# Two layer norms' row normalisation, moved from VectorE's subtract and multiply to ScalarE's scale and shift

## The chip, the cores and the metric

The kernel runs on one core of a Trainium2 chip. The metric is the device time of one execution in microseconds. Before the change it is 1503.35 us, the median of 3 runs (1502.75 to 1503.53).

## What is computed

Two transformer layers on 32 sequences of 256 tokens with 128 features, in fp32. The first layer is attention with 16 heads of 8 and a causal mask, then a mixture of 16 experts; the second is a long convolution and a mixture of 8. Only the first layer's attention, and the layer norm behind it, are touched:

```python
def _layernorm(x, axis=-1, eps=1e-05):
    m = jnp.mean(x, axis=axis, keepdims=True)
    v = jnp.var(x, axis=axis, keepdims=True)
    return (x - m) / jnp.sqrt(v + eps)
...
x = x + _L0_attn_ref(_layernorm(x, axis=-1), L0_attn_W_qkv, L0_attn_b_qkv, L0_attn_W_o, L0_attn_b_o)
x = x + _L0_ffn_ref(_layernorm(x, axis=-1), L0_ffn_w_router, L0_ffn_gate_up_proj, ...)
```

The kernel before writes a row as (x - m) * r, where r is 1 / sqrt(v + eps). The kernel with the change writes it as x * r + s, where s = -m * r.

## The kernel before

The attention stage is a software pipeline over the 32 sequences, written out engine by engine. Each engine has its own program (`tensor_program`, `scalar_program`, `vector_program`, `gpsimd_program`, `sync_program`), and the programs meet through semaphores only, so each engine works strictly in the order in which its program is written. An iteration `c` handles several sequences at once, each at another step: sequence c+3 is normalised and projected to Q and K (lag A), c+2 is loaded in stacked form (L), c+1 gets its scores and their row maxima (B), c its exponentials and weighted sums (C), c-1 its output projection and second layer norm's statistics (E), c-2 its second normalisation and router logits (R). Iterations 4 to 27 are a hardware loop with three iterations in its body; those around it are written out. Every iteration is cut into 12 units `i`, and a side job (a transpose, a copy, a normalisation) is hung on a fixed unit.

What the steps of the prediction touch, per iteration:

- GpSimd (POOL) starts with `inverse_deviation(0)`: line 585 and line 588 turn the variances of sequence c+3 into `ln_rstd`. Then it masks the exponentials (`cut`, line 598, four groups of two instructions; a group waits for its exponentials), adds the output bias (line 630), splits Q and K into three bf16 parts (`split`, lines 611, 613, 615, 617), and between them does `inverse_deviation(1)` for the second layer norm. The two last splits end an iteration, so the first layer norm's `ln_rstd` of the next iteration comes after them.
- VectorE (DVE) normalises at unit 1 (line 517, `xn2`, sequence c-2, two instructions of 128x128) and at unit 2 (line 526, `xn1`, sequence c+3, two instructions), ahead of the row maximum of the same unit (line 569). Behind them stand the attention's division (lines 534 and 536, unit 3) and the copy of the router's logits (lines 543 and 544, unit 6).
- ScalarE (ACT) does at unit 0 an exponential (line 438), at unit 1 a copy of the attention's output (line 430) and an exponential, at unit 2 a copy of the transposed row maxima (line 425, `shiftT`) and an exponential, at unit 3 two copies of the transposed `xn2` (lines 450 and 451, `xT` and `xn2T`) and an exponential, and so on; at unit 8 the bias add of Q and K (lines 470 and 471), then the exponential of unit 8.
- TensorE (PE) at unit 2 transposes the row maxima (line 273), at unit 3 transposes `xn2` (line 357) and then the attention's output in two sets of four (line 365). These side jobs share two PSUM banks in turn: the first set of four waits until ACT has copied `shiftT`, the second until ACT has copied `xn2T`. At unit 6 it transposes `xn1` (line 388), into the bank that DVE's line 544 empties. Lines 294 and 315 are the scores, line 333 the weighted sums.
- SyncE (SP) issues the DMAs: the shift rows go out at line 203 and back into `Qs` at line 205, the stacked loads at lines 233 and 236, the second norm's rows to a table at line 244, the split parts at lines 250 to 253.

Of the kernel before, what the change touches and what calls it, by code (L numbers as in the profile page):

```python
# [4 lines left out]
F32 = mybir.dt.float32  # L5
BF16 = mybir.dt.bfloat16
I32 = mybir.dt.int32
ALU = mybir.AluOpType
ACT = mybir.ActivationFunctionType
AX = mybir.AxisListType  # L10

P = 128
D = 128
NB, T = 32, 256
NT = NB * T // P
TPB = T // P
# [21 lines left out]
def attention_phase(nc, ctx, env):  # L38
# [10 lines left out]
    sb, ps, sem = env.sb, env.ps, env.sem  # L49
    X, xT, logits0 = env.X, env.xT, env.logits0  # L50
# [4 lines left out]
    ln_mv = sb(ctx, "ln_mv", [P, 2, TPB, 2], F32)  # L55
    ln_var = sb(ctx, "ln_var", [P, 2, TPB], F32)
    ln_rstd = sb(ctx, "ln_rstd", [P, 2, TPB], F32)
    xn1 = sb(ctx, "xn1", [P, TPB, D], F32)
    xn1T = sb(ctx, "xn1T", [P, NBUF, T], F32)
    qk = sb(ctx, "qk", [P, 2, T], F32)  # L60
# [12 lines left out]
    xn2 = sb(ctx, "xn2", [P, TPB, ROW], F32)  # L73
# [16 lines left out]
    ln1_stat = sem(ctx, "ln1_stat")  # L90
    ln1_var = sem(ctx, "ln1_var")
    ln1_rstd = sem(ctx, "ln1_rstd")
    ln1_out = sem(ctx, "ln1_out")
    bo_added = sem(ctx, "bo_added")
    split_step = sem(ctx, "split_step")
# [10 lines left out]
    ln2_rstd = sem(ctx, "ln2_rstd")  # L106
    ln2_out = sem(ctx, "ln2_out")
# [11 lines left out]
    table_out = env.table0_out  # L119


    A, L, B, C, E, R = 3, 2, 1, 0, -1, -2
# [4 lines left out]
    def iterations(eng, body):  # L127
        for it in range(FIRST, LOOP0):
            body(0, it)
        with eng.Fori(0, LOOPS) as j:  # L130
            for u in range(NBUF):
                body(j, LOOP0 + u)
        for it in range(LOOP0 + NBUF * LOOPS, LAST):
            body(0, it)

    def on(j, c, lag):

        return not isinstance(j, int) or 0 <= c + lag < NB

    def seq(j, c, lag):  # L140

        b = c + lag
        return NBUF * j + b, b % NBUF, j + b // NBUF

    def need(eng, s, value):

        if not isinstance(value, int) or value > 0:
            eng.wait_ge(s, value)
# [15 lines left out]
    def side_use(j, c, name):  # L164

        at = [n for n, _ in SIDE].index(name)
        bank = at % 2
        mine = [(n, lag) for i, (n, lag) in enumerate(SIDE) if i % 2 == bank]
        before = sum(0 <= it + lag < NB for it in range(FIRST, c) for _, lag in mine)
        for n, lag in mine:  # L170
            if n == name:
                break
            before += 0 <= c + lag < NB
        return bank, before + j * (NBUF * len(mine))

    def side_data(eng, j, c, name):

        bank, before = side_use(j, c, name)
        wait_alone(eng, side_drained[bank], before + 1)

    def side_full(eng, j, c, name):

        bank, before = side_use(j, c, name)
        eng.wait_ge(side_filled[bank], before + 1)
        return side[bank], side_drained[bank]
# [8 lines left out]
    scale = float(DH) ** -0.5  # L194
# [221 lines left out]
    def scalar_program(act):  # L416
        nc.scalar.preload_act_table(ACT.Exp)
        env.weights_wait(act)

        def copy_shift(j, c, lag, half):  # L420
            b, p, n = seq(j, c, lag)
            src, drained = side_full(act, j, c, f"shift{half}")
            if on(j, c, lag - 1):
                act.wait_ge(shift_out[half], 16 * b)
            nc.scalar.activation(shiftT[:, half, :], src[0:HALF, 0:T], ACT.Copy).then_inc(drained, 1)

        def copy_outputs(j, c, lag, g):
            b, p, n = seq(j, c, lag)
            act.wait_ge(pv_done, NG * b + g + 1)
            nc.scalar.activation(OT[:, p, g, :], o_bank[:, 0:T], ACT.Copy).then_inc(o_drained, 1)  # L430

        def exponentials(j, c, i):
            b, p, n = seq(j, c, C)
            g, part = divmod(i, 3)
            act.wait_ge(st_filled, UNITS * b + i + 1)
            if part == 0:
                need(act, pv_done, NG * (b - 1) + g + 1)
            nc.scalar.activation(probs[g][:, part * 512:(part + 1) * 512], st_bank[i % ST_BANKS][:, :], ACT.Exp,  # L438
                                 scale=scale).then_inc(exp_done, 1)

        def iteration(j, c):
            for i in range(UNITS):
                if i == 1 and on(j, c, E):
                    copy_outputs(j, c, E, NG - 1)
                if i == 2 and on(j, c, C):
                    copy_shift(j, c, C, 1)
                if i == 3 and on(j, c, R):
                    b, p, n = seq(j, c, R)
                    src, drained = side_full(act, j, c, "x2T")
                    nc.scalar.activation(xT[:, bass.ds(b * T, T)], src[:, 0:T], ACT.Copy)  # L450
                    nc.scalar.activation(xn2T[:, :], src[:, 0:T], ACT.Copy).then_inc(drained, 1)
                if i == 5 and on(j, c, E):
                    src, drained = side_full(act, j, c, "onT")
                    nc.scalar.activation(OnT[:, :], src[:, 0:T], ACT.Copy).then_inc(drained, 1)
                if i == 6 and on(j, c, A):
                    b, p, n = seq(j, c, A)
                    src, drained = side_full(act, j, c, "x1T")
                    nc.scalar.activation(xn1T[:, p, :], src[:, 0:T], ACT.Copy).then_inc(drained, 1)
                if i == 7 and on(j, c, B):
                    copy_shift(j, c, B, 0)  # L460
                if i == 7 and on(j, c, R):
                    b, p, n = seq(j, c, R)
                    side_data(act, j, c, "logits")
                    nc.scalar.activation(decay[:, 0, :], env.best0[:, bass.ds(2 * b, TPB)], ACT.Exp, scale=-1.0
                                         ).then_inc(decay_done, 1)
                if i == 8 and on(j, c, A):
                    b, p, n = seq(j, c, A)
                    src, drained = side_full(act, j, c, "qk")
                    need(act, split_step, 4 * b)
                    nc.scalar.activation(qk[:, 0, :], src[:, 0:T], ACT.Identity, bias=w.bq[:, 0:1])  # L470
                    nc.scalar.activation(qk[:, 1, :], src[:, T:2 * T], ACT.Identity,
                                         bias=w.bk[:, 0:1]).then_inc(drained, 1)
                if on(j, c, C):
                    exponentials(j, c, i)
                if i in (5, 8, 11) and on(j, c, C):
                    copy_outputs(j, c, C, (i - 5) // 3)
        iterations(act, iteration)


# [10 lines left out]
    def vector_program(dve):  # L490
        env.weights_wait(dve)

        def iteration(j, c):
            for i in range(UNITS):
                if i == 0 and on(j, c, B):
                    b, p, n = seq(j, c, B)
# [5 lines left out]
                if i == 0 and on(j, c, A):  # L502
                    b, p, n = seq(j, c, A)
# [6 lines left out]
                    for t in range(TPB):  # L510
                        nc.vector.bn_aggr(ln_mv[:, 0, t, :], ln_stats[:, 0, t, :]).then_inc(ln1_stat, 1)
                if i == 1 and on(j, c, R):
                    b, p, n = seq(j, c, R)
                    dve.wait_ge(ln2_rstd, b + 1)
                    need(dve, table_out, 16 * b)
                    for t in range(TPB):
                        nc.vector.tensor_scalar(xn2[:, t, 0:D], X[:, 2 * b + t, :], ln_mv[:, 1, t, 0:1],
                                                ln_rstd[:, 1, t:t + 1], ALU.subtract, ALU.mult
                                                ).then_inc(ln2_out, 1)
                if i == 2 and on(j, c, A):  # L520
                    b, p, n = seq(j, c, A)
                    dve.wait_ge(ln1_rstd, b + 1)
                    if on(j, c, A - 1):
                        side_full(dve, j, c - 1, "x1T")
                    for t in range(TPB):
                        nc.vector.tensor_scalar(xn1[:, t, :], X[:, 2 * b + t, :], ln_mv[:, 0, t, 0:1],
                                                ln_rstd[:, 0, t:t + 1], ALU.subtract, ALU.mult
                                                ).then_inc(ln1_out, 1)
                if i == 3 and on(j, c, E):
                    b, p, n = seq(j, c, E)  # L530
                    for t in range(TPB):
# [7 lines left out]
                if i == 6 and on(j, c, R):  # L539
                    b, p, n = seq(j, c, R)  # L540
# [5 lines left out]
                if i == 8 and on(j, c, R):  # L546
                    b, p, n = seq(j, c, R)
# [4 lines left out]
                if i == 10 and on(j, c, E):  # L552
                    b, p, n = seq(j, c, E)
# [11 lines left out]
                if on(j, c, B):  # L565
                    b, p, n = seq(j, c, B)
                    t, h0, nh = unit_heads(i)
# [1479 lines left out]
```

## Time and profile before

| what | value |
|---|---|
| median of 3 runs | 1503.35 us (1502.75 to 1503.53) |
| the profiled execution: span from first to last instruction (the profile lists no other time for it) | 1505.5 us |
| busy share of the span: PE, DVE, ACT, POOL | 81%, 66%, 43%, 48% |
| mean granted TensorE clock, share of full speed | 0.920 |
| stretch of the attention loop, 65 to 600 us: PE, DVE, ACT, POOL busy | 473.8, 398.7, 346.5, 327.8 us |

The profile is of one execution, taken by the hardware profiler. Times in its rows are microseconds from the start of the span. An idle gap in square brackets in front of an instruction is put down to whatever ended last before it.

### The profile page before, as it was taken

What the parts mean: (1) busy time and instruction counts of PE and PEld (TensorE: products, weight loads), DVE (VectorE), ACT (ScalarE), POOL (GpSimd) and SP (SyncE); (2) the same over time, 40 slices, a digit from 0 to 9 for tenths busy, and PEclk for the clock granted to TensorE, in tenths of its full rate; (3) what the DMA queues carried; (4) which work ended last, traced back from release to release, by engine and by line L of the source; (5) the groups of instructions that cost most, each with busy time, mean ns of one, the idle gap of its engine ahead of it and who ended that gap; (6) DMA issues with size and microseconds to landing.
All of it is one profiled execution on the core that took longest, in us unless ns stands there. A gap on an engine that the chain in (4) does not pass through costs nothing. (4 is left out here: it accounts for less than half of the span.)

```text
span 1505.5 us, 34425 instructions
## 1 busy us (share of the span) xinstructions
PE 1222.3 (81%) x9718; PEld 900.2 (60%) x9719; DVE 990.3 (66%) x2849; ACT 649.0 (43%) x1495; POOL 729.1 (48%) x947
## 2 busy tenths in 40 slices
PE   1698888888888889699899967988886268999871
PEld 1466666666666666366566635766665167888640
DVE  3577677777777776666366635688865595677533
ACT  0366666666666667111244412434452103555310
POOL 4466566666666664001255447654321005555476
PEclk9999999999999999799999968899998557999996
DMA  8544444344443441500133311011000002235315
GB/s 200 124 110 109 113 106 104 104 102 110 114 111 104 103 114 45 218 39 11 26 78 82 73 40 29 20 44 37 16 15 15 29 0 53 73 81 75 60 52 154
DMA packets 114050, 116.39 MB, mean 77 GB/s; under 512 B 18352, under 2 KB 101824, under 8 KB 108960
## 3 DMA queue, kind: packets, MB, share of 16 engines
q1 hardware_dynamic: 104448, 95.66, 23.9%
q0 software_dynamic: 9536, 19.90, 7.0%
q8 instruction: 35, 0.57, 0.2%
q14 instruction: 31, 0.25, 0.1%
HBM read 72.89 MB, written 41.05 MB: 76 GB/s over the span
## 5 line engine op out<-in xcount | busy, mean ns | idle before, releaser
L569 DVE TENSOR_REDUCE neg_max<-s 128x2 f32<-128x512 f32 (+1 forms) x384 | 254.2, 683 | 111.2 <-PE s L294 110.9
L438 ACT ACTIVATE probs<-st 128x512 f32<-128x512 f32 x384 | 222.0, 596 | 141.0 <-PE st L315 131.0
L598 POOL TENSOR_SCALAR_AFFINE_SELECT probs<-probs 128x512 f32<-128x512 f32 x256 | 160.1, 636 | 181.8 <-ACT probs L438 181.5
L1055 POOL DMA_INDIRECT e_xs<-table,e_at x170 | 161.2, 948 | 133.3 <-DVE e_h L1167 60.8
L1113 PE MATMUL e_gb<-e_gu,e_xsT 128*128 x522 | 180.4, 457 | 0.1
L315 PE MATMUL st<-Qs,Ks 73*128 73x256 bf16 (+1 forms) x1024 | 150.1, 249 | 32.6 <-DMA Qs<-shift_rows 31.4
L294 PE MATMUL s<-Ks,Qs 128*128 128x128 bf16 (+1 forms) x1536 | 154.7, 224 | 21.9 <-DMA Qs<-q_parts 20.8
L294 PEld LDWEIGHTS s<-Ks,Qs 128*128 128x128 bf16 (+1 forms) x1536 | 112.1, 100 | 55.7 <-DMA Qs<-q_parts 20.5
L1150 ACT ACTIVATE e_gate<-e_gb,e_xs 128x128 f32<-128x128 f32 (+1 forms) x261 | 94.3, 397 | 113.0 <-PE e_gb L1113 112.9
L1161 DVE COPY e_hT<-e_hb 128x256 f32<-128x256 f32 x170 | 72.2, 425 | 82.4 <-PE e_hb L1122 82.2
L770 PE MATMUL e_r<-xT,e_shared_gu 128*128 (+1 forms) x192 | 95.3, 635 | 22.6 <-DVE e_hidden L937 22.6
L333 PE MATMUL o<-probs,V 128*32 128x256 f32 (+1 forms) x2048 | 111.7, 336 | 0.9 <-POOL probs L598 0.9
L1167 DVE SCALAR_TENSOR_TENSOR e_h<-e_gb,e_xs,e_gate 128x128 f32<-128x128 f32 (+1 forms) x261 | 93.2, 386 | 20.8 <-ACT e_gate L1150 13.6
L1132 PE MATMUL e_yb<-e_down,e_hT 128*128 x680 | 103.9, 276 | 0.1
L315 PEld LDWEIGHTS st<-Qs,Ks 73*128 73x128 bf16 x1024 | 72.8, 99 | 44.6 <-DMA Qs<-shift_rows 26.9
L1113 PEld LDWEIGHTS e_gb<-e_gu,e_xsT 128*128 128x128 f32 x522 | 87.9, 195 | 10.2 <-issue 4.8
L1144 ACT ACTIVATE e_xsT<-e_xb 128x128 f32<-128x128 f32 x170 | 47.1, 277 | 105.4 <-PE e_xb L1105 99.4
L843 ACT ACTIVATE e_gate_s<-e_r 128x512 f32<-128x512 f32 x48 | 28.7, 597 | 143.8 <-PE e_r L770 143.8
L1132 PEld LDWEIGHTS e_yb<-e_down,e_hT 128*128 128x128 f32 x680 | 89.4, 192 | 0.8 <-issue 0.8
L937 DVE TENSOR_TENSOR e_hidden<-e_r,e_gate_s 128x512 f32<-128x512 f32 x48 | 31.7, 688 | 77.9 <-PE e_r L781 75.8
L1462 ACT ACTIVATE modT<-c,mod_b 128x512 f32<-128x512 f32 x64 | 41.8, 681 | 90.4 <-PE c L1381 90.4
L333 PEld LDWEIGHTS o<-probs,V 128*32 128x32 f32 x2048 | 54.0, 110 | 40.7 <-issue 7.7
(211 smaller groups left out, 2507.1 us busy)
## 6 DMA issues: line engine op xcount, KB each, us to landing
Ks<-k_parts SPq DMA_DIRECT2D x96, 192.0 KB
Qs<-q_parts SPq DMA_DIRECT2D x64, 192.0 KB
e_sorted_y<-e_ys SPq DMA_DIRECT2D x41, 256.0 KB, 2.2
Qs<-q_parts SPq DMA_DIRECT2D x32, 200.0 KB
k_parts<-parts SPq DMA_DIRECT2D x32, 192.0 KB, 2.1
q_parts<-parts SPq DMA_DIRECT2D x32, 192.0 KB, 2.4
table<-xn SPq DMA_DIRECT2D x32, 132.0 KB, 2.1
table<-xn SPq DMA_DIRECT2D x8, 528.0 KB, 4.0
```

The lines of the kernel that those rows point to most:

```text
L294: last = nc.tensor.matmul(dst[:, at:at + P], Qs[p][rows, h0 + h, t * P:(t + 1) * P], Ks[p][rows, h0 + h, k * P:(k + 1) * P], start=(at == ...
L315: last = nc.tensor.matmul(out, k, q, start=(at == 0), stop=(at == len(heads) - 1), skip_group_check=True)
L333: last = nc.tensor.matmul(out, V[p][:, k, GH * g + h, :], pr, start=(k == 0), stop=(k == TPB - 1), skip_group_check=True)
L438: nc.scalar.activation(probs[g][:, part * 512:(part + 1) * 512], st_bank[i % ST_BANKS][:, :], ACT.Exp, scale=scale).then_inc(exp_done, 1)
L569: nc.vector.tensor_reduce(neg_max[:, p, t, h0:h0 + nh], s_bank[i % S_BANKS][:, 0:nh * (t + 1) * P].rearrange("p (h k) -> p h k", h=nh), AX ...
L598: nc.gpsimd.affine_select(out=tile, in_=tile, compare_op=ALU.is_ge, fill=0.0, base=0, pattern=[[0, GH], [1, P]], channel_multiplier=-1).th ...
L770: last = nc.tensor.matmul(gu_bank[2 * f + which][:, :], w.shared_gu[:, which, f * P:(f + 1) * P], xT[:, bass.ds(k * CHUNK, CHUNK)], start= ...
L1055: nc.gpsimd.indirect_dma_start(out=xs[u][:, :], out_offset=None, in_=m.table, in_offset=bass.IndirectOffsetOnAxis(ap=at[c][:, u:u + 1], ax ...
L1113: last = nc.tensor.matmul(gu_bank[r % 2][:, 2 * F * k:2 * F * (k + 1)], xsT[r % 2][:, :], w.gu[:, bass.ds(offsets[k], 2 * F)], start=(k == 0),
L1132: last = nc.tensor.matmul(y_bank[r % 2][:, :], hT[r % HRING][:, f, :], w.down[:, bass.ds(offsets[k] + part * D, D)], start=(f == 0), stop= ...
L1150: nc.scalar.activation(gate[r % HRING][:, F * k:F * (k + 1)], gu_bank[r % 2][:, 2 * F * k:2 * F * k + F], ACT.Silu, scale=xs[r % XRING][:, ...
L1167: nc.vector.scalar_tensor_tensor(out=h[r % HRING][:, F * k:F * (k + 1)], in0=gu_bank[r % 2][:, 2 * F * k + F:2 * F * (k + 1)], scalar=xs[r ...
```

## The change

Line numbers below this point are those of the kernel before. VectorE no longer writes the normalised rows. It computes a small `ln_shift` = -mean * rstd, one instruction of 128x2 per layer norm and sequence, at the place in its program where it normalised. ScalarE writes the rows, two instructions of 128x128 per layer norm and sequence, with the scale and the shift as operands; the two groups stand first in ScalarE's units 1 and 2. The waits move with them: for the table DMA (`table_out`) at unit 1, and for the bank of `x1T` at unit 2. TensorE's, GpSimd's and SyncE's programs are the same as before.

```diff
+        def normalise(dst, layer, b, done):
+            for t in range(TPB):
+                nc.scalar.activation(dst[:, t, 0:D], X[:, 2 * b + t, :], ACT.Identity,
+                                     bias=ln_shift[:, layer, t:t + 1], scale=ln_rstd[:, layer, t:t + 1]
+                                     ).then_inc(done, 1)
+
         def iteration(j, c):
             for i in range(UNITS):
+                if i == 1 and on(j, c, R):
+                    b, p, n = seq(j, c, R)
+                    act.wait_ge(ln2_shift, b + 1)
+                    need(act, table_out, 16 * b)
+                    normalise(xn2, 1, b, ln2_out)
+                if i == 2 and on(j, c, A):
+                    b, p, n = seq(j, c, A)
+                    act.wait_ge(ln1_shift, b + 1)
+                    if on(j, c, A - 1):
+                        side_full(act, j, c - 1, "x1T")
+                    normalise(xn1, 0, b, ln1_out)
                 if i == 1 and on(j, c, E):
                     copy_outputs(j, c, E, NG - 1)
                 if i == 2 and on(j, c, C):
...
     def vector_program(dve):
...
+        def shift_of(layer, b, rstd, done):
+            dve.wait_ge(rstd, b + 1)
+            nc.vector.scalar_tensor_tensor(out=ln_shift[:, layer, :], in0=ln_mv[:, layer, :, 0], scalar=-1.0,
+                                           in1=ln_rstd[:, layer, :], op0=ALU.mult, op1=ALU.mult
+                                           ).then_inc(done, 1)
...
                 if i == 1 and on(j, c, R):
-                    b, p, n = seq(j, c, R)
-                    dve.wait_ge(ln2_rstd, b + 1)
-                    need(dve, table_out, 16 * b)
-                    for t in range(TPB):
-                        nc.vector.tensor_scalar(xn2[:, t, 0:D], X[:, 2 * b + t, :], ln_mv[:, 1, t, 0:1],
-                                                ln_rstd[:, 1, t:t + 1], ALU.subtract, ALU.mult
-                                                ).then_inc(ln2_out, 1)
+                    shift_of(1, seq(j, c, R)[0], ln2_rstd, ln2_shift)
                 if i == 2 and on(j, c, A):
-                    b, p, n = seq(j, c, A)
-                    dve.wait_ge(ln1_rstd, b + 1)
-                    if on(j, c, A - 1):
-                        side_full(dve, j, c - 1, "x1T")
-                    for t in range(TPB):
-                        nc.vector.tensor_scalar(xn1[:, t, :], X[:, 2 * b + t, :], ln_mv[:, 0, t, 0:1],
-                                                ln_rstd[:, 0, t:t + 1], ALU.subtract, ALU.mult
-                                                ).then_inc(ln1_out, 1)
+                    shift_of(0, seq(j, c, A)[0], ln1_rstd, ln1_shift)
```

On ScalarE, in the loop's last iteration, units 0 to 3 stand like this before (`ISA` and `REGISTER_ALU` are register work of the queue; the names behind "waits" are semaphores):

```order
L438 ACTIVATE probs<-st 128x512 [waits pv_done,st_filled]
L429 REGISTER_ALU
L430 ACTIVATE OT<-o 128x256 [waits pv_done]
L435 ISA
...
L425 ACTIVATE shiftT<-side 8x256 [waits shift_out1,side_filled1]
L435 REGISTER_ALU
L438 ACTIVATE probs<-st 128x512 [waits st_filled]
L184 REGISTER_ALU
L450 ISA [waits side_filled0]
L450 ACTIVATE xT<-side 128x256
L451 ACTIVATE xn2T<-side 128x256
```

And with the change (lines are 3 higher up to the new function and 20 higher behind the new groups; `xn` is `xn2` in the first pair, `xn1` in the second):

```order
L446 ISA [waits table0_out,ln2_shift]
L446 ACTIVATE xn<-X,ln_shift,ln_rstd 128x128
...
L441 ACTIVATE probs<-st 128x512 [waits st_filled]
L459 REGISTER_ALU
L446 ISA [waits side_filled1,ln1_shift]
L446 ACTIVATE xn<-X,ln_shift,ln_rstd 128x128
L446 ISA
L446 ACTIVATE xn<-X,ln_shift,ln_rstd 128x128
L187 REGISTER_ALU
L428 ACTIVATE shiftT<-side 8x256 [waits shift_out1,side_filled1]
L438 REGISTER_ALU
L441 ACTIVATE probs<-st 128x512 [waits st_filled]
```

Each pair stands ahead of what ScalarE did first in that unit: the wait for `ln1_shift`, and the pair behind it, are now ahead of `shiftT`, of unit 2's exponential and, after it, of `xT` and `xn2T`.

## Rows read from the trace of the kernel before

**Rows 1.** Stretches of time: length, busy us of each engine (instructions), PE clock, DMA
```profile
65.00:600.00 535.00, 473.80 (x5624) 339.45 (x5624) 398.65 (x1021) 346.49 (x773) 327.79 (x510) 0.99 0.41 104
```

**Rows 2.** The waits, 65 to 600 us: who for whom, us, times, longest
```profile
PEld side L365 <- ACT xn2T L451: 22.2, 30, 0.8
...
PE side L388 <- DVE best L544: 7.1, 22, 0.3
```

**Rows 3.** Timeline of ACT, one instruction per iteration: iterations 1 and 28
```profile
84.26 0.47 ACT L471 ACTIVATE qk<-side,bk 128x256 f32<-128x256 f32 x1
...
553.25 0.47 ACT L471 ACTIVATE qk<-side,bk 128x256 f32<-128x256 f32 x1
```

**Rows 4.** Timeline of all engines, one iteration and into the next: start, us, what, idle before
```profile
302.73 0.37 ACT L425 ACTIVATE shiftT<-side 8x256 bf16<-8x256 f32 x1
...
303.00 0.70 POOL L588 TENSOR_TENSOR ln_rstd<-ln_var,minus_half 128x2 f32<-128x2 f32 x1
...
303.29 0.60 ACT L438 ACTIVATE probs<-st 128x512 f32<-128x512 f32 x1 [0.19 <-PE st L315]
...
303.66 1.23 POOL L598 TENSOR_SCALAR_AFFINE_SELECT probs<-probs 128x512 f32<-128x512 f32 x2
...
303.83 1.14 DVE L526 TENSOR_SCALAR xn<-X,ln_mv,ln_rstd 128x128 f32 x2 [0.30 <-POOL ln_rstd L588]
304.05 0.39 ACT L451 ACTIVATE xn2T<-side 128x256 f32<-128x256 f32 x1
304.46 0.29 SPq L203 DMA_DIRECT2D shift_rows<-shiftT  x1
...
304.49 0.66 PE L365 MATMUL side<-ident,OT 128*128 128x128 f32 x4 [0.58 <-ACT xn2T L451]
...
308.68 0.43 PE L388 MATMUL side<-ident,xn 128*128 128x128 f32 x2 [0.33 <-DVE best L544]
...
312.35 0.60 ACT L438 ACTIVATE probs<-st 128x512 f32<-128x512 f32 x1
...
317.39 0.39 PE L315 MATMUL st<-Qs,Ks 73*128 73x256 bf16 x2 [0.81 <-DMA Qs<-shift_rows]
...
320.31 0.70 POOL L588 TENSOR_TENSOR ln_rstd<-ln_var,minus_half 128x2 f32<-128x2 f32 x1
```

**Rows 5.** Timeline of an earlier iteration, PE's second set of line 365 and ACT's exponential of unit 8
```profile
236.18 0.66 PE L365 MATMUL side<-ident,OT 128*128 128x128 f32 x4 [0.58 <-ACT xn2T L451]
...
243.33 0.60 ACT L438 ACTIVATE probs<-st 128x512 f32<-128x512 f32 x1
```

**Rows 6.** The convolution stage's layer norm: timeline rows of DVE, POOL and ACT
```profile
960.13 2.33 POOL L1660 TENSOR_TENSOR X<-X,out_b 128x1024 f32<-128x1024 f32 x1
960.17 2.31 DVE L1594 SCALAR_TENSOR_TENSOR c_shift<-c_mv,c_rstd 128x8 f32<-128x8 f32 x1 [0.91 <-POOL c_rstd L1650]
...
993.12 2.25 DVE L1594 SCALAR_TENSOR_TENSOR c_shift<-c_mv,c_rstd 128x8 f32<-128x8 f32 x1 [1.11 <-POOL c_rstd L1650]
...
995.71 3.18 ACT L1471 ACTIVATE xn<-X,c_shift,c_rstd 128x128 f32 x8 [6.83 <-DVE c_shift L1594]
```

**Rows 7.** Single lines, whole run: times, then ns least/median/most, first and last start, forms
```profile
L1594 DVE SCALAR_TENSOR_TENSOR c_shift<-c_mv,c_rstd x8: 167/2274/2319, 960.2 to 1175.3; 128x8 f32<-128x8 f32 x8
...
L1471 ACT ACTIVATE xn<-X,c_shift,c_rstd x64: 477/478/493, 962.5 to 1178.2; 128x128 f32<-128x128 f32 x48, 128x128 f32 x16
...
L517 DVE TENSOR_SCALAR xn<-X,ln_mv,ln_rstd x64: 337/351/1264, 90.5 to 611.2; 128x128 f32 x48, 128x128 f32<-128x128 f32 x16
```

**Rows 8.** Stretches of time around two falls of PE's clock (columns as in rows 1)
```profile
176.20:179.60 3.40, 1.74 (x26) 0.99 (x27) 1.29 (x5) 0.70 (x2) 2.99 (x5) 1.00 0.15 43
179.60:183.00 3.40, 3.40 (x23) 2.39 (x20) 2.57 (x6) 2.11 (x6) 1.13 (x3) 0.51 0.52 155
...
227.40:230.80 3.40, 1.90 (x26) 1.12 (x18) 3.21 (x12) 0.90 (x2) 3.17 (x6) 1.00 0.10 38
230.90:234.20 3.30, 3.30 (x27) 1.52 (x26) 1.77 (x5) 1.58 (x3) 2.06 (x4) 0.50 0.34 100
```

More of the change, by code:

```diff
@@ L57, in attention_phase @@
     ln_rstd = sb(ctx, "ln_rstd", [P, 2, TPB], F32)
+    ln_shift = sb(ctx, "ln_shift", [P, 2, TPB], F32)
     xn1 = sb(ctx, "xn1", [P, TPB, D], F32)
@@ L92, in attention_phase @@
     ln1_rstd = sem(ctx, "ln1_rstd")
+    ln1_shift = sem(ctx, "ln1_shift")
+    ln2_shift = sem(ctx, "ln2_shift")
     ln1_out = sem(ctx, "ln1_out")
```

## The prediction

> **What bounds the kernel now.** I read first the busy times of the attention loop, then who waits for whom there, then one iteration in order of time. In the loop PE is busy 89% of the time (473.8 of 535 us), DVE 75%, ACT 65%, POOL 61% [rows 1]. No engine is full, so I look for a chain that comes back to itself. Two waits return once per iteration: PE's second set of line 365 waits for ACT's `xn2T`, and PE's line 388 waits for DVE's line 544 [rows 2]. From iteration 1 to 28 the loop takes (553.25 - 84.26) / 27 = 17.37 us per iteration [rows 3].
>
> Rows 4 show one iteration. Four times matter. **X** is the end of ACT's exponential of unit 8: 312.35 + 0.60 = 312.95. **R** is the end of POOL's reciprocal root of the first layer norm: 303.70, and in the next iteration 321.01. **O** is the start of PE's second set of line 365: 304.49. PE's line 388 starts at 308.68.
>
> - X to the next R is 321.01 - 312.95 = 8.06 us. There POOL works through its program (mask, split, mask, second layer norm, split, first layer norm); the change leaves it alone.
> - R to X goes through DVE: `xn1` is ready at 303.83 + 1.14 = 304.97 (R + 1.27), DVE then works until line 544 lets PE start line 388 at 308.68, and X follows 4.27 later. 1.27 + 3.71 + 4.27 + 8.06 = 17.31, which is the iteration. So this ring of POOL, DVE, PE and ACT sets the pace today, and `xn1` is on it.
> - ACT is not on it: `shiftT`, unit 2's exponential and `xn2T` start at 302.73, 303.29 and 304.05, the first two before R. O, at R + 0.79, ends 0.58 us of waiting on PE, but PE waits again at line 388, so an earlier O would gain nothing.
>
> **The change, part by part.**
>
> 1. *DVE loses four instructions per iteration and gets two small ones.* The `ln1_shift` instruction can start 0.13 after R, as line 526 does [rows 4]. Its price is bounded by its twin in the convolution stage: 0.17 at least, but 2.31 where POOL ran a 2.33 us instruction over the same time [rows 6, 7]. Here POOL starts two masks (1.23 us together) right at R [rows 4], so I take the end of the first: about 0.52, ready at R + 0.65. If nothing holds it: R + 0.30.
>
> 2. *ACT's first norm (unit 2).* From DVE's end to ACT's start it took 995.71 - 995.37 = 0.34 at the twin, inside a hardware loop [rows 6]; 24 of the 27 iterations are in one, so 0.34, and at least 0. Each row instruction takes 0.48 [rows 7], and eight take 3.18, so they follow each other every (3.18 - 0.48) / 7 = 0.39 [rows 6]: two cost 0.77.
>
> 3. *What is queued behind this wait.* `shiftT`, unit 2's exponential, `xT` and `xn2T` stand behind it in ACT's queue, and PE's two sets of line 365 wait for `shiftT` and for `xn2T`. `shiftT` to the exponential is 0.37 without the idle 0.19 (302.73, 303.29), the exponential's start to the end of `xn2T` is 304.44 - 303.29 = 1.15, and PE starts 0.05 later [rows 4]. So O comes at R + 0.65 + 0.34 + 0.77 + 0.37 + 1.15 + 0.05 = R + 3.33, instead of R + 0.79 (lowest: R + 0.30 + 0.77 + 0.37 + 1.15 + 0.05 = R + 2.64).
>
> 4. *PE from O to X.* It was 312.95 - 304.49 = 8.46 here, with the wait on DVE inside. In an iteration where O came late and DVE was ahead it was 243.93 - 236.18 = 7.75 [rows 5]; I take that. DVE's relief is spent here: it is now early, and no one needs it.
>
> 5. *ACT's second norm (unit 1).* Two more instructions (0.77), the shift and the wait for the table's DMA now stand ahead of a copy and an exponential. Both were done when `shiftT` started at 302.73 [rows 4], 1.96 before ACT could start the first norm, at R + 0.99 = 304.69; that wait covers them. Without this cover they would cost 0.77 and the shift's 0.17 to 0.5.
>
> 6. *SP and the DMAs.* No DMA is added. The shift rows that left at 304.46 leave after `shiftT`, now at about R + 2.2, which is 1.4 later; what depends on them, up to PE's wait at 317.39 [rows 4], moves 1.4 later, less than the iteration grows. Cost nothing.
>
> The ring is then POOL 8.06, ACT 3.33, PE 7.75: 19.14 us, or 1.77 more than 17.37; times 27 iterations, **48 us**.
>
> 7. *PE's clock.* PE's work per iteration stays the same, 89% of 17.37 = 15.4 us, so its idle time grows from 2.0 to 3.7 us, nearly all of it between its transpose of row maxima and O. In the two places of rows 8 the granted clock falls to half (1.2 of 2.4 GHz), behind stretches in which PE was busy 1.74 and 1.90 of 3.40 us [rows 8]. The new wait leaves PE a stretch of about 4 us before O in which it has under 1 us of work, so I expect such a fall in nearly every iteration, and its slow part behind O, where PE is the bound. At half clock PE did 23 and 27 matmuls in 3.40 and 3.30 us, 7.5 per us, against 5624 / 473.8 = 11.9 per busy us over the loop: 1.0 to 1.5 us lost per fall. I take 1.4. Bounds: 0, if the clock holds; 2.5, if it stays low twice as long with part of that in the wait.
>
> With it the iteration is 20.54, 3.17 more; times 27, **85.6 us**. Iterations 0 and 1 and the last ones add under 2, not counted. No table load is to be paid: line 471 runs the same function between exponentials in every iteration today [rows 3].
>
> A rule speaks against the change: the Trainium skill (ScalarE: Activation LUTs, Rules for kernel authors) says to put adds and multiplies on VectorE, not on ScalarE. The rows agree on the price, 0.34 undisturbed against 0.48 [rows 7]; by that alone the change would cost 4 x 0.14 x 32 = 18 us if all of it were on the path. The sum above is larger for another reason: the place in the queue.
>
> The sum is made on the profiled execution, whose span, 1505.5, is 2.15 above the median of the three runs. I put it on the median: 1503.35 + 85.6 = **1589**.
>
> **The rivals.**
>
> - *The ring through ACT, but the clock holds* (25%). For it: the single gaps of PE stay short, with work between them. Against it: the two falls had more work around them. Time: 1503.35 + 48 = 1551; with the lowest of step 3, 18.45 per iteration, 1533.
> - *Faster: the ring through DVE is simply shortened* (5%). DVE's part up to the shift is R + 0.65 instead of R + 1.27, 0.62 less per iteration: 1503.35 - 17 = 1487. It decides if ACT reaches its new wait after R, so that nothing queues behind it. For it: in the iteration of rows 5, O came late for another reason. Against it: in rows 4 ACT was ready for that wait at 302.73, when `shiftT` started, 0.97 before R. The Trainium skill (Perfetto Trace Analysis, Optimizing Scalar/DVE Operations) says that work may well go from a saturated DVE to ScalarE; by that rule this rival would win, but DVE at 75% is not saturated here.
> - *No change that can be measured* (4%): the late O is made up elsewhere on PE. Against it: 2.54 us later per iteration is more than PE's 2.0 us of idle.
> - *Slower than the range's top* (6%): the clock stays low for most of PE's work; 2.5 us per iteration instead of 1.4 gives 1619.
>
> **How the numbers follow.** The forecast, 1589, has 60%. The range takes in the clock that holds and most of the clock's upper bound: 1538 to 1612; the likeliest case alone has 1575 to 1606. A measurement of this kernel tells about 0.2% from no change. Faster 5%, same 4%, slower 91%.
>
> **What would show it.** Right: ACT's longest wait in the loop is for DVE's shift; PE waits over 2 us for ACT at line 365's two sets together; DVE's wait in front of line 388 is gone; iterations of about 20.5 us; a clock at half speed once per iteration (19.1 and a steady clock would be the first rival). Wrong: an iteration under 17.4, or ACT reaching the new wait after R.

## The result and the profile after

The kernel with the change takes 1618.8 us (median of 4 runs, 1618.06 to 1625.05) against 1503.2 us before (median of 4). The ratio is 1.077, interval 1.074 to 1.079: slower by 115.6 us, 6.8 above the top of the range. The profiled execution took 1618.8 us, with a span of 1616.9.

The waits of the attention stage, 65 to 700 us (who for whom, us in total, times, longest), answer to [rows 2]:

```profile
PE side L368 <- ACT shiftT L428: 76.9, 29, 2.9
...
ACT xn L446 <- DVE ln_shift L515: 69.2, 54, 1.5
...
PEld side L368 <- ACT xn2T L471: 15.8, 29, 0.7
...
PE st L318 <- DMA Qs<-shift_rows: 2.7, 3, 1.3
...
PEld side L391 <- DVE best L557: 0.2, 1, 0.2
```

PE now waits 2.7 us per iteration for `shiftT` ahead of its first set (line 365 before, 368 now), a wait that was not in the list before. ACT waits for the small shift instruction. PE's wait for DVE ahead of the transposes of `xn1` (line 388 before, 391 now), 22 times before, is gone but for one of 0.2 us. So the place that bounds has moved from DVE's queue to ACT's.

One iteration of the changed kernel in order of time, rows of the timelines of ACT, POOL, DVE and PE put together; it answers to [rows 4]:

```profile
299.90 0.60 ACT L441 ACTIVATE probs<-st 128x512 f32<-128x512 f32 x1
...
305.45 0.62 POOL L628 TENSOR_SCALAR parts<-qk_rest 128x512 bf16<-128x512 f32 x1
...
305.93 0.15 DVE L515 SCALAR_TENSOR_TENSOR ln_shift<-ln_mv,ln_rstd 128x2 f32<-128x2 f32 x1
...
307.79 0.70 POOL L601 TENSOR_TENSOR ln_rstd<-ln_var,minus_half 128x2 f32<-128x2 f32 x1
308.45 0.64 POOL L611 TENSOR_SCALAR_AFFINE_SELECT probs<-probs 128x512 f32<-128x512 f32 x1
308.52 0.58 DVE L515 SCALAR_TENSOR_TENSOR ln_shift<-ln_mv,ln_rstd 128x2 f32<-128x2 f32 x1 [1.85 <-POOL ln_rstd L601]
...
309.24 0.88 ACT L446 ACTIVATE xn<-X,ln_shift,ln_rstd 128x128 f32 x2 [1.40 <-DVE ln_shift L515]
310.02 0.36 ACT L428 ACTIVATE shiftT<-side 8x256 bf16<-8x256 f32 x1
310.29 0.57 ACT L441 ACTIVATE probs<-st 128x512 f32<-128x512 f32 x1
310.43 2.12 PE L368 MATMUL side<-ident,OT 128*128 128x128 f32 x8 [2.85 <-ACT shiftT L428]
...
311.03 0.36 ACT L471 ACTIVATE xn2T<-side 128x256 f32<-128x256 f32 x1
```

With X, R and O as in the prediction: X is 300.50 and R is 308.49, 7.99 later. The shift is ready at R + 0.61, ACT starts the rows at R + 0.75, `shiftT` follows 0.78 later, `xn2T` ends at 311.39, R + 2.90, and PE's second set can start about 0.05 later. ACT idles 1.40 us in front of its rows with `shiftT` and the exponential queued behind them, and PE idles 2.85 us behind both.

ACT's bias add of unit 8 marks the iterations, as in [rows 3]: iteration 1, three successive iterations in the middle, iteration 28 (timeline of ACT):

```profile
86.33 0.47 ACT L491 ACTIVATE qk<-side,bk 128x256 f32<-128x256 f32 x1
...
299.54 0.47 ACT L491 ACTIVATE qk<-side,bk 128x256 f32<-128x256 f32 x1
...
319.46 0.47 ACT L491 ACTIVATE qk<-side,bk 128x256 f32<-128x256 f32 x1
...
342.67 0.47 ACT L491 ACTIVATE qk<-side,bk 128x256 f32<-128x256 f32 x1
...
364.38 0.47 ACT L491 ACTIVATE qk<-side,bk 128x256 f32<-128x256 f32 x1
...
665.16 0.47 ACT L491 ACTIVATE qk<-side,bk 128x256 f32<-128x256 f32 x1
```

From iteration 1 to 28 the mean is (665.16 - 86.33) / 27 = 21.44 us, 4.07 more than before; 27 times that is 110 of the 111.4 us by which the span grew. The three in the middle take 19.92, 23.21 and 21.71, and this pattern repeats. The stretches of the changed kernel, columns as in [rows 1], say why they differ:

```profile
65.00:690.00 625.00, 527.06 (x5388) 375.94 (x5380) 349.74 (x927) 370.14 (x848) 318.78 (x495) 0.85 0.35 88
...
290.20:297.00 6.80, 6.80 (x52) 5.03 (x49) 3.02 (x8) 2.94 (x6) 1.66 (x3) 0.50 0.65 137
310.70:314.10 3.40, 3.35 (x22) 2.70 (x20) 1.93 (x6) 1.28 (x4) 1.33 (x2) 0.51 0.25 63
331.10:341.30 10.20, 9.85 (x66) 7.37 (x66) 4.51 (x11) 4.43 (x12) 2.50 (x4) 0.50 0.50 117
...
307.40:310.60 3.20, 0.35 (x3) 0.17 (x2) 1.18 (x2) 1.80 (x5) 1.49 (x3) 1.00 0.54 164
```

The mean granted clock of the loop is 0.85, against 0.99 [rows 1]. From iteration 3 on PE's clock is at half speed once per iteration, for 6.8, 3.4 and 10.2 us in turn. The iteration's length goes with it: 19.92 us holds the fall of 3.4, 23.21 the one of 10.2, and 21.71 one of 6.8. The last row is the stretch ahead of the fall of 3.4 us: PE had 0.35 us of work in 3.2.

### The profile page after: what moved, and what is told of

Its sections match the earlier page's. It is cut to its first block and busy times, and to the rows that moved or that the text cites. A ratio compares the mean times of both kernels' runs of the same rounds, so it can differ in the third digit from the quotient of the medians.

```text
span 1616.9 us, 34593 instructions
## 1 busy us (share of the span) xinstructions
PE 1293.4 (80%) x9718; PEld 948.1 (59%) x9719; DVE 950.5 (59%) x2785; ACT 695.4 (43%) x1623; POOL 730.6 (45%) x947
## 5 line engine op out<-in xcount | busy, mean ns | idle before, releaser
L582 DVE TENSOR_REDUCE neg_max<-s 128x2 f32<-128x512 f32 (+1 forms) x384 | 258.6, 684 | 178.6 <-PE s L297 176.0
L297 PE MATMUL s<-Ks,Qs 128*128 128x128 bf16 (+1 forms) x1536 | 177.6, 248 | 19.3 <-DMA Qs<-q_parts 19.0
L318 PE MATMUL st<-Qs,Ks 73*128 73x256 bf16 (+1 forms) x1024 | 173.4, 278 | 4.9 <-DMA Qs<-shift_rows 3.9
L297 PEld LDWEIGHTS s<-Ks,Qs 128*128 128x128 bf16 (+1 forms) x1536 | 132.0, 113 | 58.7 <-DMA Qs<-q_parts 20.0
L336 PE MATMUL o<-probs,V 128*32 128x256 f32 (+1 forms) x2048 | 122.8, 362 | 2.0 <-POOL probs L611 1.2
L368 PE MATMUL side<-ident,OT 128*128 128x128 f32 x256 | 52.6, 340 | 85.6 <-ACT shiftT L428 77.4
L446 ACT ACTIVATE xn<-X,ln_shift,ln_rstd 128x128 f32 (+1 forms) x128 | 56.1, 485 | 111.0 <-DVE ln_shift L515 110.9
L318 PEld LDWEIGHTS st<-Qs,Ks 73*128 73x128 bf16 x1024 | 85.3, 111 | 12.6 <-ACT probs L441 7.0
L368 PEld LDWEIGHTS side<-ident,OT 128*128 128x128 f32 x256 | 33.2, 165 | 101.2 <-ACT shiftT L428 73.3
```

The source lines that it names most:

```text
L297: last = nc.tensor.matmul(dst[:, at:at + P], Qs[p][rows, h0 + h, t * P:(t + 1) * P], Ks[p][rows, h0 + h, k * P:(k + 1) * P], start=(at == ...
L318: last = nc.tensor.matmul(out, k, q, start=(at == 0), stop=(at == len(heads) - 1), skip_group_check=True)
L336: last = nc.tensor.matmul(out, V[p][:, k, GH * g + h, :], pr, start=(k == 0), stop=(k == TPB - 1), skip_group_check=True)
L582: nc.vector.tensor_reduce(neg_max[:, p, t, h0:h0 + nh], s_bank[i % S_BANKS][:, 0:nh * (t + 1) * P].rearrange("p (h k) -> p h k", h=nh), AX ...
```

## The experiments

The theory: the first norm's rows on ACT wait for POOL's root; `shiftT`, an exponential and `xn2T` are queued behind them; PE waits for those; and PE's clock falls after each such wait. The rivals: the price of the row instructions on ACT, wherever they stand; the second norm's move; and, for the clock, that it is a side effect and the ring alone takes 21.4 us.

**The first norm back on VectorE.** In the changed kernel, `xn1` is written by VectorE as before, `xn2` by ScalarE.

```diff
-                if i == 2 and on(j, c, A):
-                    b, p, n = seq(j, c, A)
-                    act.wait_ge(ln1_shift, b + 1)
...
-                    shift_of(0, seq(j, c, A)[0], ln1_rstd, ln1_shift)
+                        nc.vector.tensor_scalar(xn1[:, t, :], X[:, 2 * b + t, :], ln_mv[:, 0, t, 0:1],
...
```

> The first layer norm's rows are written by VectorE again, at its unit 2; the second's stay on ScalarE. Theory (ScalarE's queue waits for the first norm's root, R, and PE waits behind it, then PE's clock falls): without that wait ScalarE reaches xn2T at about R + 0.9, the ring through VectorE sets the pace as before, 1500 to 1508 us, and PE's clock falls two or three times in the loop as before. Rival 'the price of the row instructions on ScalarE, wherever they stand': half of the 115 us stays, about 1560. Rival 'the second norm's wait does it': about 1618.

Measured: 1509.3 us, ratio to before 1.0035 (1.0016 to 1.0054). The stretch of the loop:

```profile
65.00:600.00 535.00, 475.15 (x5606) 336.56 (x5610) 369.24 (x987) 357.88 (x828) 326.62 (x509) 0.99 0.40 104
```

The clock is at 0.99 again and the iteration is 17.20 us. Nearly the whole loss is in the first norm's move. The median lies 1 us above what the theory expected, and the loop is not where it is lost, since the loop is not longer than before; that 0.35% was not followed further.

**The second norm back on VectorE.** The other half undone: `xn2` on VectorE, `xn1` on ScalarE.

```diff
-                    act.wait_ge(ln2_shift, b + 1)
-                    need(act, table_out, 16 * b)
-                    normalise(xn2, 1, b, ln2_out)
...
+                        nc.vector.tensor_scalar(xn2[:, t, 0:D], X[:, 2 * b + t, :], ln_mv[:, 1, t, 0:1],
...
```

> The second layer norm's rows are written by VectorE again, at its unit 1; the first's stay on ScalarE at unit 2. Theory: the whole loss stays, 1605 to 1622 us, with xn2T's end at R + 2.9 as in the changed kernel. Rival 'the price of the row instructions': about 1560. Rival 'the second norm's wait does it': about 1503.

Measured: 1623.4 us, ratio 1.080 (1.075 to 1.086). PE's waits (65 to 700 us):

```profile
PE side L368 <- ACT shiftT L428: 68.4, 28, 3.3
```

The median is 1.4 us above the range expected. The second norm's move costs nothing beside the first's: the iteration is 21.44 us, as with both. The rival of the price is out as well: half of the row instructions make either all of the loss or none.

**The same instructions at a later place.** ScalarE's group for the first norm moves from unit 2 to unit 4.

```diff
-                if i == 2 and on(j, c, A):
+                if i == 4 and on(j, c, A):
                     b, p, n = seq(j, c, A)
                     act.wait_ge(ln1_shift, b + 1)
```

> As the changed kernel, but ScalarE's group for the first norm (its wait and its two instructions) stands at unit 4, behind xT, xn2T and unit 3's exponential, instead of at unit 2. Same instructions on every engine. Theory: PE's line 365 sets wait no longer for the root, the clock stays up, and VectorE's part of the old ring is 0.6 us shorter: 1485 to 1500 us. Rival 'the price of the row instructions': no change, 1600 to 1620. Rival 'the clock falls because PE has less to do at all': 1580 or more.

Measured: 1497.9 us, ratio 0.9955 (0.9937 to 0.9973). This is the version that beats both kernels, by 0.45% and 7.5%. Its loop's stretch, its iterations (ACT's mark; 17.08 us in the mean), its waits (65 to 600 us), and PE's wait for the shift rows in two successive iterations:

```profile
65.00:600.00 535.00, 474.71 (x5656) 337.37 (x5656) 352.85 (x965) 372.71 (x892) 328.27 (x514) 0.98 0.41 104
```

```profile
85.62 0.47 ACT L491 ACTIVATE qk<-side,bk 128x256 f32<-128x256 f32 x1
...
308.45 0.47 ACT L491 ACTIVATE qk<-side,bk 128x256 f32<-128x256 f32 x1
...
326.64 0.47 ACT L491 ACTIVATE qk<-side,bk 128x256 f32<-128x256 f32 x1
...
343.23 0.47 ACT L491 ACTIVATE qk<-side,bk 128x256 f32<-128x256 f32 x1
...
546.85 0.47 ACT L491 ACTIVATE qk<-side,bk 128x256 f32<-128x256 f32 x1
```

```profile
POOL X L643 <- ACT xn L446: 68.9, 28, 2.7
PE st L318 <- DMA Qs<-shift_rows: 28.9, 28, 1.5
```

```profile
315.57 0.39 PE L318 MATMUL st<-Qs,Ks 73*128 73x256 bf16 x2 [1.09 <-DMA Qs<-shift_rows]
...
331.55 0.39 PE L318 MATMUL st<-Qs,Ks 73*128 73x256 bf16 x2 [0.32 <-DMA Qs<-shift_rows]
```

With the same instructions on every engine 121 us are gone, so the place in the queue is the cause, not the price. The clock is at 0.98. The rows now come late for POOL's bias add (68.9 us), and the iteration is not longer for it. Of the two iterations in the middle the first takes 18.19 and the next 16.59; later in the loop most of the longer ones take 17.1 to 17.3. In the first PE waits 1.09 us for the shift rows' DMA, in the next 0.32. This wait is not new; in the kernel before it was as long (65 to 600 us):

```profile
PE st L315 <- DMA Qs<-shift_rows: 30.2, 28, 1.5
```

VectorE's ring is shorter, and every second iteration shows it. That the DMA's wait is what stretches the others is argued from these rows and not shown.

**The extra PE work.** The changed kernel, with 36 more bf16 matmuls on PE between the transposes of `xn2` and the two sets; they write a scores bank that the next scores start afresh.

```diff
+                if i == 3 and on(j, c, E) and on(j, c, B):
+                    b, p, n = seq(j, c, B)
+                    need(pe, s_drained, UNITS * b + i - S_BANKS + 1)
+                    for k in range(SPIN):
+                        nc.tensor.matmul(s_bank[i % S_BANKS][:, 0:P], Qs[p][:, 0, 0:P], Ks[p][:, 0, 0:P],
+                                         start=True, stop=True, skip_group_check=True)
```

> As the changed kernel, but PE runs 36 extra bf16 matmuls of 128x128 into a scores bank that the next scores overwrite, just ahead of the two sets that wait for ScalarE; about 2.2 us at full clock, inside the gap of 2.85. Theory (two terms: the ring without the clock is 7.99 + 2.98 + 7.75 = 18.7 us, the clock adds 2.9): the clock holds, iterations of 18.7 to 19.0, 1538 to 1550 us. Rival 'the ring alone gives 21.6, the clock is a side effect': 1615 to 1625, with the clock high.

Measured: 1545.7 us, ratio 1.028 (1.026 to 1.030): with more work, 73 us less than the changed kernel. PE's timeline around one wait, POOL's root and ACT's exponentials of unit 8 in the same iteration, the marks of iterations 1 and 28, and the loop's stretch:

```profile
316.66 2.17 PE L367 MATMUL s<-Ks,Qs 128*128 128x128 bf16 x36
319.59 0.66 PE L375 MATMUL side<-ident,OT 128*128 128x128 f32 x4 [0.75 <-ACT shiftT L435]
320.59 0.66 PE L375 MATMUL side<-ident,OT 128*128 128x128 f32 x4 [0.35 <-ACT xn2T L478]
```

```profile
309.06 0.60 ACT L448 ACTIVATE probs<-st 128x512 f32<-128x512 f32 x1
...
316.94 0.70 POOL L608 TENSOR_TENSOR ln_rstd<-ln_var,minus_half 128x2 f32<-128x2 f32 x1
...
327.75 0.60 ACT L448 ACTIVATE probs<-st 128x512 f32<-128x512 f32 x1
```

```profile
85.45 0.47 ACT L498 ACTIVATE qk<-side,bk 128x256 f32<-128x256 f32 x1
...
589.16 0.47 ACT L498 ACTIVATE qk<-side,bk 128x256 f32<-128x256 f32 x1
```

```profile
65.00:600.00 535.00, 493.98 (x6275) 372.13 (x6273) 338.56 (x905) 356.78 (x829) 313.40 (x486) 1.00 0.39 101
```

The clock stays up, and the iteration is (589.16 - 85.45) / 27 = 18.66 us: the ring without the clock, for which the expectation had 18.7. Its parts are unchanged by the extra work: X is 309.66 and R 317.64, 7.98 later; O is 320.59, R + 2.95; the next X is 328.35, 7.76 after O. This splits the loss: by the medians 42.5 us remain when the clock holds, and 73.1 go with the clock (by the ratios to before, 1.028 and 1.077, 42 and 74).

**A third of the extra work.** The same with `SPIN = 12`.

> As e4, but with 12 extra matmuls (about 0.7 us) instead of 36. The ring without the clock is the same 18.7. Theory: the clock's term goes with the work that PE lacks ahead of the second set; with 0.7 of 2.85 us filled, part of the falls stay: between 1546 and 1619, I take 1590. Rival (any activity in the gap keeps the clock): 1546. Rival (only a full gap does): 1619.

Measured: 1627.0 us, ratio 1.081 (1.078 to 1.084). The stretch of its loop:

```profile
65.00:690.00 625.00, 550.28 (x5712) 401.52 (x5704) 349.06 (x925) 368.16 (x844) 318.33 (x495) 0.84 0.35 88
```

The expectation, 1590, missed: with 12 matmuls the loop's mean clock is 0.84, against 0.85 without them, and the kernel is no faster than without them. The clock's term does not shrink in proportion to the gap that is filled.

**The wait alone.** As the version with the later place, but the bare wait for the shift stays at unit 2.

```diff
+                if i == 2 and on(j, c, A):
+                    act.wait_ge(ln1_shift, seq(j, c, A)[0] + 1)
                 if i == 4 and on(j, c, A):
                     b, p, n = seq(j, c, A)
-                    act.wait_ge(ln1_shift, b + 1)
                     if on(j, c, A - 1):
```

> As e3 (ScalarE writes the first norm's rows at unit 4), but the bare wait for the shift stays at unit 2, in front of shiftT. It tells the wait from the two instructions behind it. Theory: the wait alone holds shiftT until about R + 0.75, so PE's second set starts at R + 2.1 to 2.2 instead of R + 2.98; the ring without the clock is 17.9 us (1518 in all), and with clock falls in most iterations 1550 to 1600. Rival 'the two instructions at unit 2 do it, the wait is free': as e3, 1498.

Measured: 1612.2 us, ratio 1.070 (1.068 to 1.073), 12 above the range expected with falls of the clock. Its waits (65 to 600 us), R and O in one iteration, marks and stretch:

```profile
PE side L368 <- ACT shiftT L428: 48.5, 24, 2.1
...
ACT shiftT L428 <- DVE ln_shift L516: 32.7, 24, 1.4
```

```profile
344.79 0.70 POOL L602 TENSOR_TENSOR ln_rstd<-ln_var,minus_half 128x2 f32<-128x2 f32 x1
...
347.70 0.95 PE L368 MATMUL side<-ident,OT 128*128 128x128 f32 x4 [0.35 <-ACT xn2T L472]
```

```profile
85.56 0.47 ACT L492 ACTIVATE qk<-side,bk 128x256 f32<-128x256 f32 x1
...
654.66 0.47 ACT L492 ACTIVATE qk<-side,bk 128x256 f32<-128x256 f32 x1
```

```profile
65.00:690.00 625.00, 545.39 (x5500) 387.60 (x5492) 355.43 (x943) 373.36 (x864) 321.74 (x502) 0.83 0.35 89
```

One wait, with no instruction of work behind it, makes 106 (by the ratio) to 109 (by the medians) of the 115.6 us. Without the two instructions behind it O comes at R + 2.21 (347.70 and 345.49) instead of R + 2.95, 0.74 us sooner, but the iteration is 21.08 instead of 21.44: the clock is low for 6.8 or 10.2 us in nearly every iteration here, and takes back about half of what the ring gained.

**The shift instruction later as well.** As the version with the later place, and VectorE's shift for the first norm moves from unit 2 to unit 3, behind that unit's row maximum.

```diff
-                if i == 2 and on(j, c, A):
+                if i == 3 and on(j, c, A):
                     shift_of(0, seq(j, c, A)[0], ln1_rstd, ln1_shift)
```

> As e3, and VectorE's small shift instruction moved behind the row maximum of unit 2, so that this one no longer waits for the root. Theory: in e3 iterations of 16.6 us alternate with longer ones that begin with PE waiting for the shift rows' DMA, so a ring over two iterations through SyncE's queue is the bound there; this edit then gives nothing more, 1492 to 1500. Rival (VectorE's ring is still the bound): 0.5 us per iteration, about 1484.

Measured: 1502.5 us (1497.5 to 1509.8, 12 runs), ratio 0.9985 (0.9967 to 1.0004): no difference from before that can be told. The median is 2.5 us above the range expected. The iteration in its profile is 17.02, against 17.08 in the version with the later place. The rival, VectorE's ring as the bound there, is out; that the bound is the ring through SyncE's queue is argued from PE's wait for the DMA and was not tried by itself.

## Why the prediction was wrong, and where it was right

The direction, the mechanism and the place were as forecast. The step that failed is step 7: the size of the clock's term, 1.4 us per iteration in the sum and 2.8 by the runs.

- **What bounded before (right as far as it goes).** The ring POOL, DVE, PE, ACT through `xn1`: with VectorE freed of it and ACT's queue not blocked (the later place), the iteration falls under the 17.37 of before, but to 17.08 only. A third wait returned once per iteration and was longer than the two that I named: PE's for the shift rows' DMA, 30.2 us in 28 times.
- **Steps 1 to 3 (right, a little too long).** The shift took 0.58, over POOL's first mask, and was ready at R + 0.61 (forecast 0.65); in unit 1, where it began in the last 0.14 us of a split on POOL, its twin took 0.15. The Trainium skill (SBUF — State Buffer, Who interferes with whom) says that a VectorE instruction with two SBUF inputs contends with a GpSimd instruction that reads SBUF. The trace agrees: each of the two ended 0.01 us after POOL's instruction, at 309.10 and 306.08. ACT started 0.14 after the shift was ready (forecast 0.34), and the rest to `xn2T`'s end took 2.15 (forecast 2.29). O came at R + 2.95 instead of R + 3.33.
- **Step 4 (right).** PE's way from O to X at full clock: 328.35 - 320.59 = 7.76 with the extra work (forecast 7.75).
- **Steps 5 and 6 (right).** The second norm costs nothing while the first one waits, and no DMA became the bound: PE's wait for the shift rows' DMA shrank to 2.7 us in 3 times.
- **The ring without the clock (a little too long).** Forecast 19.14 per iteration; measured 18.66. That is 1.29 more than before instead of 1.77: 35 us over the 27 iterations, where the sum had 48. The medians differ by 42.5; where the other 7 or 8 us lie was not followed.
- **Step 7 (wrong in size).** The fall in nearly every iteration came, and its price per us at half clock was about as forecast: 52 + 22 + 66 = 140 matmuls in 20.4 us, 6.9 per us, where I had 7.5. But I took a fall to last 3.4 us, as in the two places that I read [rows 8], and it lasts 3.4, 6.8 or 10.2, 6.8 in the mean. At 6.9 matmuls per us instead of 11.9, 6.8 us lose 2.9 (an estimate), and the runs agree: the term is 21.44 - 18.66 = 2.8 us per iteration, not 1.4, and above my bound of 2.5: 73 us, not 38. The rival that I gave 6%, a clock that stays low for most of PE's work, came nearest, but the clock was low for 6.8 of 21.4 us, not for most of PE's work. Its 1619 is near the result by luck: its ring, 0.48 too long, makes up for its clock term, 2.5 instead of 2.8.
- **The rivals.** The clock that holds is what the kernel with the extra PE work shows: 1545.7, forecast 1551. The faster rival, the shortened ring through DVE, exists too, if the wait stands later: 1497.9, not 1487. The saving shows in every second iteration; what holds the others back, perhaps the wait for the shift rows' DMA, is the part that I had not priced.

Why the clock comes back after 3.4 us in one iteration and after 10.2 in the next, with PE busy 9.85 of the 10.2, is not settled. The lengths repeat with where the fall lies in the iteration (310.70 - 299.54 = 11.2 us behind ACT's mark for the short one, 331.10 - 319.46 = 11.6 for the long one), but no run isolates that.

## What to carry to other kernels

When work moves to another engine, what counts is the place in that engine's queue: a wait for something that comes late holds everything written behind it, and an engine with a third of its time free can become the bound. Put the moved group behind whatever others wait for, and only then judge the price of its instructions. If TensorE gets a new wait in every iteration, price the clock as a term of its own, with falls of more than the shortest length seen, and test it with idle matmuls in the gap.

## What the hardware showed that I had not expected

- A fall of PE's clock lasted 3.4, 6.8 or 10.2 us, although PE was busy nearly all of that time (3.35 of 3.40, 6.80 of 6.80, 9.85 of 10.20).
- The clock's term is not a sum on top of the ring: an O that came 0.74 us sooner (the wait alone) shortened the iteration by 0.36 only, and 12 extra matmuls in the gap of 2.85 us gave nothing back, while 36 of them held the clock at 1.00 and gave back 73 us.
